# A conditioned S5 block: the factor (lam_bar-1)/lam moved from B to C, ScalarE and the second turn reordered, lambda loaded as columns

## What was changed

The factor q = (lam_bar-1)/lam leaves the state: the state is run with plain B, and q is multiplied into C by two small matmuls (`other_q`, `same_q`). B's transpose needs no lambda then. `other_turned` and `same_turned` move from ScalarE to VectorE. Lambda and log_step are loaded as columns in place of a row, a matmul and a copy; the bias bm of the first two modulations is loaded as columns too and added by ScalarE. B is loaded once in place of twice, C as one copy in place of two. ScalarE's order in the start-up changes, among other things the first gelu (which loads its table) comes ahead of the second chunk's normalization; in turn i == 2 gelu(1) comes ahead of norm2 on ScalarE, and scale_w behind the second state on VectorE. The cut diff:

```diff
 # SyncE
             def load_lam(source, k, landed):
-                sp.dma_start(lam_rows[:, k, :, :], source.rearrange("(o g p) -> o g p", o=1, g=1)
-                             .broadcast_to([1, 4, P])).then_inc(landed, 16)
+                sp.dma_start(lam[:, k:k + 1], source.rearrange("(g p o) -> g p o", g=1, o=1)
+                             .broadcast_to([4, P, 1])).then_inc(landed, 16)
...
-            for table, upper, lower in ((b_swapped, B_im, B_re), (b_parts, B_re, B_im)):
-                sp.dma_start(table[0:P, :], upper).then_inc(b_landed, 16)
-                sp.dma_start(table[P:R, :], lower).then_inc(b_landed, 16)
+            sp.dma_start(b_parts[0:P, :], B_re).then_inc(b_landed, 16)
+            sp.dma_start(b_parts[P:R, :], B_im).then_inc(b_landed, 16)
...
 # GpSimd, carry_matrices
-                pool.wait_ge(b_bar_ready, 1)
 # VectorE
-            dve.wait_ge(lam_in_psum, 1)
-            link(dve.tensor_copy(lam[:, 2:3], p_t1[:, 2:3]))
+            dve.wait_ge(log_step_landed, 16)
...
-            dve.wait_ge(lam_in_psum, 2)
-            note(dve.tensor_copy(lam[:, 0:2], p_t2[:, 0:2]))
+            dve.wait_ge(lam_landed, 32)
...
             dve.wait_ge(lam_bar_ready, 1)
+            dve.wait_ge(other_ready, 1)
+            dve.tensor_scalar(other_turned[:, :], other_all[0:R, :], lam_bar_im[0:R, :], None, ALU.mult) \
+               .then_inc(turned_ready, 1)
+            dve.wait_ge(chain, count["chain"])
+            dve.tensor_tensor(lam_bar_re, decay, cos, ALU.mult).then_inc(lam_bar_ready, 1)
+            note(dve.scalar_tensor_tensor(num_re, decay_m1, cos, cos_m1, ALU.mult, ALU.add))
             note(dve.tensor_tensor(t1, lam_bar_im, ratio_im, ALU.mult))
             link(dve.tensor_tensor(t2, lam_bar_im, ratio_re, ALU.mult))
-            dve.tensor_tensor(lam_bar_re, decay, cos, ALU.mult).then_inc(lam_bar_ready, 1)
-            link(dve.scalar_tensor_tensor(num_re, decay_m1, cos, cos_m1, ALU.mult, ALU.add))
-            link(dve.scalar_tensor_tensor(minus_q_im, num_re, ratio_im, t2, ALU.mult, ALU.subtract))
-            note(dve.tensor_scalar(signed_q_im, minus_q_im, sign[:, :], None, ALU.mult))
-            note(dve.scalar_tensor_tensor(q_re, num_re, ratio_re, t1, ALU.mult, ALU.add))
-            dve.wait_ge(b_landed, 4 * 16)
-            dve.wait_ge(chain, count["chain"])
-            link(dve.tensor_scalar(b_bar_part[:, :], b_swapped[:, :], signed_q_im[0:R, :], None, ALU.mult))
-            dve.scalar_tensor_tensor(b_bar[:, :], b_parts[:, :], q_re[0:R, :], b_bar_part[:, :],
-                                     ALU.mult, ALU.subtract).then_inc(b_bar_ready, 1)
+            dve.wait_ge(lam_bar_ready, 2)
+            dve.wait_ge(ident_ready, 1)
+            dve.tensor_scalar(same_turned[:, :], ident[0:R, 0:R], lam_bar_re[0:R, :], None, ALU.mult) \
+               .then_inc(turned_ready, 1)
+            dve.scalar_tensor_tensor(c_minus_q_im, num_re, ratio_im, t2, ALU.mult, ALU.subtract).then_inc(q_ready, 1)
+            dve.scalar_tensor_tensor(c_q_re, num_re, ratio_re, t1, ALU.mult, ALU.add).then_inc(q_ready, 1)
...
-                if i + 1 < NC - 1:
+                if i + 1 < NC - 1 and i != 2:
                     scale_w(i + 1)
                 if i >= 2 and i + 2 < NC:
                     state(i + 2, 1)
+                if i == 2:
+                    scale_w(i + 1)
...
 # ScalarE
+            for k in range(2):
+                act.dma_start(bm_col[:, k:k + 1], bm[k * D:(k + 1) * D].rearrange("(d o) -> d o", o=1)) \
+                   .then_inc(bm_col_landed, 16)
...
+            act.wait_ge(bT_plain_in_psum, 1)
+            nc.scalar.copy(bT_odd[:, 1, :], p_y[1][:, even]).then_inc(bT_ready, 1)
+            nc.scalar.copy(bT[:, even], p_y[1][:, even]).then_inc(bT_ready, 1)
             act.wait_ge(angles_ready, 1)
             nc.scalar.activation(sines[:, :], angles[:, :], ACT.Sin).then_inc(sines_ready, 1)
...
+            act.wait_ge(bT_in_psum, 1)
+            nc.scalar.copy(bT[:, odd], p_y[1][:, odd]).then_inc(bT_ready, 1)
+            act.wait_ge(q_ready, 1)
+            nc.scalar.activation(other_q[:, :, :], other_all[0:R, :].unsqueeze(1).to_broadcast([R, 2, R]), ACT.Identity,
+                                 scale=c_q[0:R, 1:2]).then_inc(q_tables_ready, 1)
+            act.wait_ge(q_ready, 2)
+            nc.scalar.activation(same_q[:, :, :], ident[0:R, 0:R].unsqueeze(1).to_broadcast([R, 2, R]), ACT.Identity,
+                                 scale=c_q[0:R, 0:1]).then_inc(q_tables_ready, 1)
...
+            nc.scalar.copy(cT_pair[even, 0:D], p_y[0][even, 2 * D:3 * D])
+            nc.scalar.copy(cT_pair[odd, D:2 * D], p_y[0][odd, 2 * D:3 * D]).then_inc(cT_ready, 1)
+            nc.scalar.activation(first_gelu[:, :], ones[0:1, 0:1], ACT.Gelu_apprx_tanh)
+            norm1(1)
...
-                if i == 1:
+                if i <= 2:
                     gelu(1, i)
                 if i + 1 < NC - 1:
                     norm2(i + 1)
-                if i >= 2:
+                if i >= 3:
                     gelu(1, i)
 # TensorE
+            turn(p_y[1][:, even], b_parts[:, :], R).then_inc(bT_plain_in_psum, 1)
...
             turn_n(0)
...
-            turn(p_t2[:, 0:R], b_bar[:, :], R)
-            pe.matmul(p_t2[:, R:2 * R], b_bar[:, :], same_turned[:, :], start=True, stop=False)
-            pe.matmul(p_t2[:, R:2 * R], b_bar[:, :], other_turned[:, :], start=False, stop=True).then_inc(bT_in_psum, 1)
...
+            pe.matmul(p_y[1][:, odd], b_parts[:, :], other_turned[:, :], start=True, stop=False)
+            pe.matmul(p_y[1][:, odd], b_parts[:, :], same_turned[:, :], start=False, stop=True).then_inc(bT_in_psum, 1)
...
+            state_inputs(0, [0])
+            pe.wait_ge(q_tables_ready, 2)
+            for start, table in ((True, other_q), (False, same_q)):
+                last = pe.matmul(p_y[0][:, 2 * D:3 * D], table[:, :, :].rearrange("k g p -> k (g p)"), cT[:, :],
+                                 start=start, stop=not start)
+            last.then_inc(cT_in_psum, 1)
+            state_inputs(0, [1])
+            state_carried(0)
+            early_skip(0, range(STEPS))
+            state_outputs(0)
```

## What the kernel has to compute

```python
Lam_bar = jnp.exp(Lam * dt)
B_bar = ((Lam_bar - 1.0) / Lam)[:, None] * Bc
Bu = jnp.einsum('bld,pd->blp', u.astype(B_bar.dtype), B_bar)
# xs[l] = Lam_bar * xs[l-1] + Bu[l], by an associative scan
_, xs = jax.lax.associative_scan(binop, (A, Bu), axis=1)
return 2.0 * jnp.einsum('blp,dp->bld', xs, Cc).real + D_diag * u
...
mod = t @ Wm + bm
shift_a, scale_a, gate_a, shift_ff, scale_ff, gate_ff = jnp.split(mod, 6, axis=-1)
y_mod = _ln(y) * (1 + scale_a[:, None]) + shift_a[:, None]
a_y = _s5(y_mod, ...)
y = y + gate_a[:, None] * a_y
...
h = jax.nn.gelu(y_mod @ W1 + b1)
return y + gate_ff[:, None] * (h @ W2 + b2)
```

## The kernel as it stood

| what | value |
|---|---|
| time, median of 3 runs | 105.62 us (105.46 to 106.13) |
| the profiled execution's own time | 105.23 us |
| its span in the profile | 103.5 us |
| TensorE (PE) busy | 96.7 us, 93% |
| VectorE (DVE) busy | 77.5 us, 75% |
| GpSimd (POOL) busy | 65.2 us, 63% |
| ScalarE (ACT) busy | 54.5 us, 53% |
| chain that ended last | PE 71%, DVE 12%, POOL 8%, ACT 3% |
| granted TensorE clock | full in all slices |

### Its profile

How to read it: one execution, slowest core, us unless ns; L and a number is a source line. 1 busy time by engine, 2 the same in 40 slices (tenths; PEclk the granted TensorE clock), 3 DMA queues, 4 the chain that set the end, 5 groups by cost and what they waited for, 6 DMA issues and landing times.

```text
span 103.5 us, 2070 instructions
## 1 busy us (share of the span) xinstructions
PE 96.7 (93%) x669; PEld 84.0 (81%) x669; DVE 77.5 (75%) x303; ACT 54.5 (53%) x121; POOL 65.2 (63%) x118
## 2 busy tenths in 40 slices
PE   3997989999999999999789999999999999999990
PEld 3894479798596989788678898989798989888990
DVE  5298886998798899999379977976695489908062
ACT  0602939794285233882777295649547352373700
POOL 2976478645974998799979897896949704000000
PEclk9999999999999999999999999999999999999999
DMA  1678991000000000200200020002001100020202
GB/s 34 146 213 212 330 306 59 6 3 0 3 0 0 0 6 3 101 0 0 101 6 0 0 101 0 0 0 103 5 0 41 60 0 0 9 101 0 101 25 76
DMA packets 4889, 5.57 MB, mean 54 GB/s; under 512 B 1160, under 2 KB 2702, under 8 KB 4879
## 3 DMA queue, kind: packets, MB, share of 16 engines
q1 hardware_dynamic: 4460, 5.25, 15.7%
q10 hardware_dynamic: 290, 0.20, 0.7%
q0 software_dynamic: 128, 0.00, 0.1%
HBM read 3.35 MB, written 2.10 MB: 53 GB/s over the span
## 4 chain that ended last, share of the span: by engine, by line
PE 71%; DVE 12%; POOL 8%; ACT 3%; issue 3%; POOLq 0%; DVEq 0%
PE p_y L1021 20%; PE p_h L986 6%; PE p_t L867 6%; PE p_h L987 5%; PE p_h L990 5%; PE p_h L983 4%; PE p_bc L949 3%; DVE raw_stats L450 3%; POOL rstd L289 3%; PE p_bc L903 3%; PE p_bc L920 2%; PE p_bc L921 2%; PE p_bc L962 2%; PE p_bc L871 2%; PE p_bc L1021 2%
## 5 line engine op out<-in xcount | busy, mean ns | idle before, releaser
L790 ACT ACTIVATE h<-p_h,b_col 128x512 f32<-128x512 f32 x32 | 21.7, 685 | 28.0 <-PE p_h L990 24.3
L1021 PE MATMUL p_y<-w_sb,h 128*128 128x128 f32 x232 | 30.6, 277 | 1.0 <-ACT h L790 1.0
L1021 PEld LDWEIGHTS p_y<-w_sb,h 128*128 128x128 f32 x232 | 28.1, 192 | 1.8 <-ACT h L790 1.5
L289 POOL TENSOR_TENSOR rstd<-var_eps,minus_half 128x4 f32<-128x4 f32 x16 | 16.8, 1048 | 0.2
L765 ACT ACTIVATE n<-x_sb,norm_bias,rstd 128x128 f32<-128x128 f32 x32 | 13.2, 483 | 1.0 <-POOL norm_bias L294 1.0
L986 PE MATMUL p_h<-v_hi,w_lo 128*128 128x512 f32 x28 | 12.3, 439 | 0.0
L987 PE MATMUL p_h<-v_hi,w_hi 128*128 128x512 f32 x28 | 11.0, 394 | 0.0
L990 PE MATMUL p_h<-v_lo,w_hi 128*128 128x512 f32 x28 | 11.0, 394 | 0.0
L775 ACT ACTIVATE n<-y,norm_bias,rstd 128x128 f32<-128x128 f32 x20 | 8.2, 482 | 2.7 <-POOL norm_bias L294 2.7
L321 POOL TENSOR_TENSOR skip<-skip_part,x_shifted 128x512 f32<-128x512 f32 x6 | 7.6, 1274 | 2.1 <-DVE w L638 1.3
L283 POOL TENSOR_SCALAR var_eps<-mean_var 128x4 f32<-128x4 f32 x16 | 3.8, 240 | 8.1 <-DVE mean_var L457 7.5
(11 more groups left out here) (224 smaller groups left out, 200.9 us busy)
## 6 DMA issues: line engine op xcount, KB each, us to landing
x_sb<-in_x_dram SPq DMA_DIRECT2D x8, 256.0 KB, 4.7
out_dram<-y SPq DMA_DIRECT2D x7, 256.0 KB, 2.0
w_sb<-in_L_cond_W_dram SPq DMA_DIRECT2D x2, 256.0 KB, 4.5
wmod<-in_L_cond_Wm_dram SPq DMA_DIRECT2D x1, 256.0 KB, 3.5
out_dram<-y SPq DMA_DIRECT2D x4, 64.0 KB, 1.5
wmod<-in_L_cond_Wm_dram ACTq DMA_DIRECT2D x1, 128.0 KB, 2.4
wmod<-in_L_cond_Wc_dram SPq DMA_DIRECT2D x1, 128.0 KB, 3.1
cond_sb<-in_cond_dram ACTq DMA_DIRECT2D x1, 64.0 KB, 1.9
```

What stands on the lines that cost most here:

```text
L289: pool.tensor_tensor(rstd[k][:, c, :], var_eps[k][:, c, :], minus_half[:, :], ALU.pow) \
L790: nc.scalar.activation(h[:, c % 2, f, :], p_h[f % 2][:, :], ACT.Gelu_apprx_tanh, bias=b1_col[:, f:f + 1]).then_inc(h_ready, 1)
L1021: ins = pe.matmul(ff_bank[:, j * D:(j + 1) * D], h[:, c % 2, f, j * NB:(j + 1) * NB], w2_sb[:, f, :], start=False, stop=ends)
```

## On the chip

The edit cost 1.6% of the run time.

The change made the kernel slower: 108.15 us median (106.56 to 108.35, 5 runs) against 105.85 (105.46 to 106.57, 5 runs) of the kernel before, a ratio of 1.016 (95% interval 1.0094 to 1.0226). Ratios leave out executions more than 1.5% above the quickest of their kernel, here two of after; the two medians alone give 1.022.

What follows compares the result with a forecast made beforehand. TensorE is fed almost without pause from about 13 us, so a serial start-up chain through VectorE, TensorE and ScalarE sets the gain: 0.7 + 0.9 + 0.1 + 0.5 = 2.2 us off 105.62, about 103.4 us, range 102.2 to 104.8.

Steps and rivals of the forecast that it cites:

- count nothing: Start-up, TensorE: matmuls dropped from its waiting time were given no effect on the forecast time.
- The step on the columns: Start-up loads: columns save two copies of lambda, but the chain also holds the first chunk's statistics; only 0.1 us gain.
- the strongest other outcome: Five column loads delay the first chunk some 3 us, scalar chain waits, about 106.8 us; slower by over 1%: 0.07.
- The shorter chain on VectorE: Start-up, VectorE: eight short operations replace nine with two of 64x128, so uT starts about 0.7 us earlier.
- The 0.9 us behind uT: Start-up, after uT: B's turn and the bT copies leave the path to the state inputs, 0.9 us gained.
- The factor's matmuls with C do end before the outputs need them: Start-up, TensorE: the q matmuls beside the state inputs, and their copies, finish before the outputs need them; no size given.
- The swapped gelu: Second turn: TensorE's 1.0 us wait for gelu lies behind four normalizations; swapping gives back about half, 0.5 us.

## Review

### Why the prediction was wrong

The forecast was 103.4 us, from four gains and no loss. The kernel took 108.15.

**The main cause of the slowdown: TensorE stood idle, and its clock fell.** The change lets TensorE turn B before the chain of lambda, but with the column loads B landed about 5 us after its issue in place of 2.4 to 2.8. So TensorE was busy for 0.03 us of the 3.0 us from 6.5 to 9.5. In four of five executions the mean granted clock was then 0.984, and they took 108.03 to 108.35 us; the fifth kept 1.0 and took 106.56. With nothing changed but 12 matmuls on constants in that stretch, all ten executions had 0.999 or more and the median was 106.76 us. That takes the ratio to the kernel before from 1.016 to 1.003. The two kernels were not run side by side on one chip, and the trace is of an execution at full clock, so where in the span the clock was low was not seen. The prediction had not considered this at all: that dropped matmuls in the waiting time "count nothing" holds only as long as the rate of TensorE does.

**The step on the columns failed.** The prediction counted 0.1 us of gain for them and named their delay of the first chunk only as the strongest other outcome, at 106.8 us with a delay of some 3 us. That outcome came, with a delay of 1.87 us: the first statistics started at 8.06 in place of 6.19 us, and the execution at full clock took 106.56. In its trace uT started 1.14 us later than before, which with 0.2 us lost behind uT makes the 1.3 us of longer span. That the two times are so near is luck, as the delay and the gains beside it were both smaller than supposed. It is not the columns of lambda by themselves: with those alone in the kernel before, the statistics started at 6.78 us and the time was that of before, ratio 0.9992. Nor is it those of bm: with lambda as a row and only bm's columns, it was 6.19 us. Both together did it: from 5.2 to 7.8 us 176 GB/s were moved with both, 265 and 251 with one. The number of small packets does not tell the two cases apart: those under 512 B rose from 1160 to 1531, but with lambda's columns alone they are 1531 too. The rate from 2.6 to 5.2 us was halved by lambda's columns with or without those of bm (145 GB/s before, 77 and 76). The Trainium skill (DMA: Bandwidth & Descriptors, "Why small descriptors are slow") says that each packet and each descriptor costs a fixed amount whatever it carries. The halved rate agrees in direction. That the columns of two queues hurt more than the sum is what the runs here add; why stays open.

**The shorter chain on VectorE was right.** 0.7 us were forecast for uT. From the first operation behind the sines to uT it took 2.20 us before (11.10 to 13.30) and 1.40 after (13.04 to 14.44), 0.80 less. But it began 1.94 us later.

**The 0.9 us behind uT were right for the first state and mis-sized for the outputs.** The first state followed uT's start by 2.88 us before and by 1.94 after. The outputs, however, followed uT's start by 4.28 us before and 4.06 after: 0.22 us of gain. The factor's matmuls with C do end before the outputs need them, as said, but they take 0.64 us of TensorE's time between the two states' inputs, and the second state came 1.43 us behind the first in place of 0.93. At the end of the kernel nothing of it is left: from uT's start to the end of the span it is 90.2 us in the trace of the kernel before and 90.3 to 90.4 in all seven traces with the moved factor. So in these traces, all at full clock, the length of the kernel goes by when uT starts.

**The swapped gelu gave nothing that shows**, where 0.5 us were forecast. TensorE's wait for gelu fell from 1.0 to 0.6 us in the page of the profile, but the normalization that gelu overtook is the start of the next turn's chain, and the wait that is left came one turn later, with a new one of 0.2 us for the feed-forward's input. With the second turn in its old order the ratio to before was 1.0043, with the new order 1.003 (both with the 12 matmuls on constants), each within about 0.003, and from uT's start to the end both took 90.3 us.

**Why taking the late loads away did not bring the gain.** With lambda as a row again the first chunk was on time, but TensorE's passes of 128 columns took 0.21 us until 9.5 to 10 us where 0.11 is full rate, and uT waited 1.62 us for its turn of the chunk. With the bias as a row too the trace shows the same (2.07 us). With the chunk and B sent ahead of the columns, uT waited 0.81 us; with five more matmuls on constants in TensorE's wait at the start as well, the passes took 0.12 us, uT started at 13.36 us without a wait, and the kernel was even with before (ratio 0.9997). There lambda was late (5.54 us in place of 4.61 for its first use), which costs about what the moved factor gives. So the factor's 0.8 us was seen on its own engine and never at the end of a trace. Whether it shows with lambda as a row and TensorE at full rate from early on stays open: no trace has both. One sign is that, with all columns taken back, one of four executions took 105.06 us, less than any of the kernel before on that chip. Its span of 103.3 us less 90.4 would put uT at about 12.9 us, which is an estimate from the other traces.

### What to carry to other kernels

Before a load is turned from a row into a column, count what stands behind it in all queues: first data and first weights come later together, and two nearly harmless sets of columns can be harmful together. Where an early operation of TensorE is put ahead of others because its data "comes early", look at when the data lands, and keep TensorE fed meanwhile; the idle time is paid again in its clock. A wait that is moved off one turn must be looked for in the next before it is booked as a gain. Where the rest of a kernel takes the same time from one instruction on, as here from uT, a gain behind that instruction has to be seen at the end before it counts.

### What the runs showed of the hardware

In the start-up TensorE's passes of 128 columns take 0.21 us at first and 0.11 us later, and the point of the change differs from trace to trace. In the kernel with 20 gapless passes from 1.11 us on, they take 0.11 us from about 5 us; with a wait of 0.97 us for the condition they take 0.21 until the middle of a group that begins at 7.38; with lambda's small matmuls and short gaps between, until 9.5 to 10. A gap does not settle it: with lambda's columns alone TensorE ran without one from 1.58 us, and its passes still took 0.21 us at 6.22 to 6.65, while the kernel before, with small matmuls and gaps, is at 0.11 from about 6.5. And in three kernels whose TensorE order is the same up to there, the same eight passes from 3.62 us took 1.45, 1.86 and 1.92 us. In all of them the granted clock of these stretches reads 1.00, so the half rate is seen only in the time of a pass. The Trainium skill (TensorE: Matmul & The Clock Gate, Part 1) says that half rate is the default and that activity releases it, at a point that varies from run to run; the traces agree on both. Whether the spread from 105.21 to 106.92 us of the kernel before on one chip comes from it, no trace here shows.
